# Attention scores on two row halves of TensorE: keys kept in two halves, q swapped per tile

## What was changed

`k_cols` no longer holds two heads side by side on 128 rows with all 2048 context rows. Its rows 0 to 63 hold the first 1024 context rows of every head, its rows 64 to 127 the other 1024. A product with the lower 64 rows and one with the upper 64 rows therefore need the q of the head on both: `q_cols` has it on one side, and `q_swap` gets the two sides of a tile's `q_cols` exchanged, by two transfers per tile. In the first stage `q_swap` is where ScalarE leaves the turned keys, and two transfers per tile place them in `k_cols`. The order of the context rows within a half changes with this, and `times_v` takes the rows of v in the same order.

```diff
-        k_cols = sb("k_cols", [P, PAIRS, TOKENS], BF16)
+        k_cols = sb("k_cols", [P, HEADS, HALF], BF16)
+        q_swap = [sb(f"q_swap{i}", [P, PAIRS, P], BF16) for i in range(2)]
...
+            def place_k(n):
+
+                g, u = n // (TILES // 2), n % 2
+                sp.wait_ge(s_ke, n + 1)
+                for e in range(2):
+                    sp.dma_start(k_cols[64 * g:64 * g + 64, e:HEADS:2, bass.ts(n % (TILES // 2), P)],
+                                 q_swap[u][64 * e:64 * e + 64, :, :]).then_inc(s_kd[u], 16)
+
+            def swap_q(t):
+
+                if t >= 2:
+                    sp.wait_ge(s_xs, 2 * HEADS * (t - 1))
+                for g in range(2):
+                    sp.dma_start(q_swap[t % 2][64 * g:64 * g + 64, :, :],
+                                 q_cols[64 - 64 * g:128 - 64 * g, :, bass.ts(t, P)]).then_inc(s_qx[t % 2], 16)
+
+            for n in range(2, TILES + 4):
+                if n < TILES:
+                    tile_in(n, n % 2)
+                if n >= 4:
+                    place_k(n - 4)
+            sp.wait_ge(s_qe, TILES)
+            for u in range(2):
+                sp.wait_ge(s_kd[u], 32 * TILES // 2)
+                swap_q(u)
...
+                    if s == 1 and t >= 1 and real(t + 1):
+                        swap_q(t + 1)
...
-            def store_k(n):
+            def store_k(n, u):
                 act.wait_ge(s_kt, n + 1)
-                act.activation(k_cols[:, :, bass.ts(n, P)], OB[:, :].bitcast(BF16).rearrange(
+                if not isinstance(n, int) or n >= 2:
+                    act.wait_ge(s_kd[u], 16 * (n - u))
+                act.activation(q_swap[u][:, :, :], OB[:, :].bitcast(BF16).rearrange(
                     "p (j n) -> p j n", j=PAIRS), ACT.Copy).then_inc(s_ke, 1)
...
             def scores(U, half):
 
                 t, s = U // HEADS, U % HEADS
-                rows = slice(64 * (s % 2), 64 * (s % 2) + 64)
+                if s == 0 and half == 0:
+                    pe.wait_ge(s_qx[t % 2], 32 * (t // 2 + 1))
                 wait(pe, s_mr, 2 * U + half - 1)
-                for b in range(2):
-                    a = HALF * half + 512 * b
-                    last = pe.matmul(X[half][:, bass.ts(b, 512)], q_cols[rows, s // 2, bass.ts(t, P)],
-                                     k_cols[rows, s // 2, a:a + 512], start=True, stop=True)
+                for g in range(2):
+                    rows = slice(64 * g, 64 * g + 64)
+                    q = q_cols[rows, s // 2, bass.ts(t, P)] if g == s % 2 else q_swap[t % 2][rows, s // 2, :]
+                    last = pe.matmul(X[half][:, bass.ts(g, 512)], q, k_cols[rows, s, bass.ts(half, 512)],
+                                     start=True, stop=True)
                 last.then_inc(s_xs, 1)
...
                 for k in range(KTH):
-                    kt = KTH * half + k
+                    kt = KTH * (k // 4) + 4 * half + k % 4
...
             pe.wait_ge(s_qe, TILES)
-            pe.wait_ge(s_ke, TILES)
+            for u in range(2):
+                pe.wait_ge(s_kd[u], 32 * TILES // 2)
```

More of the change, by code:

```diff
@@ L211, in build @@
         s_ke = sem("k_cols_stored")
+        s_kd = [sem(f"k_cols_placed{u}") for u in range(2)]
+        s_qx = [sem(f"q_halves_swapped{i}") for i in range(2)]
         s_vi = sem("v_ints_made")
@@ L542, in stage_a @@
                     store_q(n - 2)
-                    store_k(n - 2)
+                    store_k(n - 2, u)
             copy_turned(0, 0)
@@ L557, in _ @@
                 store_q(n)
-                store_k(n)
+                store_k(n, n % 2)
             def exp_row(t, s):
@@ L918, in times_v @@
                 for k in range(KTH):
-                    kt = KTH * half + k
+                    kt = KTH * (k // 4) + 4 * half + k % 4
                     last = pe.matmul(OB[:, HD * s:HD * s + HD], PT[slot][:, k, :],
-                                     v_rows[:, kt, HD * s:HD * s + HD], start=(s == 0 and kt == 0),
-                                     stop=(kt == KT - 1), skip_group_check=True)
+                                     v_rows[:, kt, HD * s:HD * s + HD], start=(s == 0 and half == 0 and k == 0),
+                                     stop=(half == 1 and k == KTH - 1), skip_group_check=True)
                 last.then_inc(s_pv, 1)
```

## The program it belongs to

```python
q = (x @ Wq + bq).reshape(1, B * N, H, hd)            # x is layer-normed, B * N = 2048, H = 16, hd = 16
kv = (cond @ Wkv + bkv).reshape(1, -1, 2, H, hd)
k, v = (kv[:, :, 0], kv[:, :, 1])
q = jnp.transpose(q * scale, (0, 2, 1, 3))
...
q = _fq_sym(q, axis=-1)
k = _fq_sym(k, axis=-1)
v = _fq_sym(v, axis=2)
attn = jnp.einsum('bhqd,bhkd->bhqk', q, k)
attn = jax.nn.softmax(attn.astype(jnp.float32), axis=-1)
attn = _fq_unsigned(attn, axis=-1)
out = jnp.einsum('bhqk,bhkd->bhqd', attn, v)
out = jnp.transpose(out, (0, 2, 1, 3)).reshape(B, N, C)
return out @ Wp + bp
```

## The kernel as it stood

| | before |
|---|---|
| time, median of 3 | 1041.71 us (1041.19 to 1043.28) |
| profiled execution, its own time | 1042.96 us |
| span of the profile | 1041.2 us |
| TensorE matmul busy | 970.1 us, 93% |
| TensorE weight load busy | 515.2 us, 49% |
| VectorE busy | 800.3 us, 77% |
| ScalarE busy | 727.7 us, 70% |
| GpSimd busy | 386.1 us, 37% |

### Profiler output for the unedited kernel

How to read it: one execution, slowest core, us unless ns; L and a number is a source line. 1 busy time by engine, 2 the same in 40 slices (tenths; PEclk the granted TensorE clock), 3 DMA queues, 4 the chain that set the end, 5 groups by cost and what they waited for, 6 DMA issues and landing times.

```text
span 1041.2 us, 21394 instructions
## 1 busy us (share of the span) xinstructions
PE 970.1 (93%) x7504; PEld 515.2 (49%) x7504; DVE 800.3 (77%) x1499; ACT 727.7 (70%) x932; POOL 386.1 (37%) x845
## 2 busy tenths in 40 slices
PE   3886679999999999999999999999999999999978
PEld 3775222345454545454544455454545454545455
DVE  5999668787888878787878787878787887878611
ACT  1555467687878777777778777877787878777722
POOL 4666101333333242433333334333333333242442
PEclk9998555699999999999999999999999999999999
DMA  5000699898999889989989898998899998898920
GB/s 162 27 29 0 235 202 177 155 172 154 162 153 166 159 161 155 162 159 161 158 160 163 158 164 149 166 157 159 156 165 155 162 158 157 161 153 164 163 46 11
DMA packets 554786, 151.95 MB, mean 146 GB/s; under 512 B 542400, under 2 KB 554176, under 8 KB 554176
## 3 DMA queue, kind: packets, MB, share of 16 engines
q1 hardware_dynamic: 554688, 150.68, 80.1%
HBM read 14.30 MB, written 2.10 MB: 16 GB/s over the span
## 4 chain that ended last, share of the span: by engine, by line
PE 74%; DVE 5%; issue 4%; DMA 3%; ACT 1%; POOL 1%; SPq 0%; DVEq 0%; ACTq 0%; POOLq 0%
PE X L906 23%; PE OB L1003 12%; PE OB L920 12%; PE FU L974 11%; PE FG L966 9%; DVE x_all L736 4%; PE FT L990 2%; DMA PT<-early 2%; PE FT L938 2%; DMA PT<-E 2%; PE FT L955 1%; ACT early L568 1%; PE FT L948 1%; ACT E L568 0%; PE FT L930 0%
## 5 line engine op out<-in xcount | busy, mean ns | idle before, releaser
L736 DVE CUSTOM_DVE_ANT_0 x_all<-X,zero,mx 128x1024 f32<-128x1024 f32 x256 | 328.4, 1283 | 97.1 <-PE X L906 80.0
L906 PE MATMUL X<-k_cols,q_cols 64*128 64x512 bf16 x1024 | 331.2, 406 | 18.3 <-DVE mx L736 14.6
L736 DVE CUSTOM_DVE_ANT_0 x_all<-X,zero 128x1024 f32<-128x1024 f32 x256 | 311.6, 1217 | 15.4 <-ACT early L568 12.7
L568 ACT ACTIVATE E<-x_all,bias,s_all 128x2048 uint16<-128x2048 f32 x128 | 267.8, 2092 | 69.1 <-POOL bias L484 57.9
L568 ACT ACTIVATE early<-x_all,bias,s_all 128x2048 uint16<-128x2048 f32 x128 | 267.7, 2091 | 49.5 <-POOL bias L484 36.7
L920 PEld LDWEIGHTS OB<-v_rows,PT 128*128 128x128 f16 x4096 | 138.6, 97 | 242.8 <-issue 204.5
L484 POOL TENSOR_SCALAR bias<-mx,nsq_all 128x1 f32<-128x1 f32 x256 | 67.1, 262 | 487.0 <-DVE mx L736 482.4
L920 PE MATMUL OB<-v_rows,PT 128*128 128x16 bf16 x4096 | 184.2, 171 | 10.4 <-DMA PT<-E 7.0
L1003 PE MATMUL OB<-d_w,h_cols 128*128 128x256 f32 (+1 forms) x544 | 152.8, 398 | 0.0
L906 PEld LDWEIGHTS X<-k_cols,q_cols 64*128 64x128 bf16 x1024 | 58.7, 95 | 170.6 <-issue 94.0
L974 PE MATMUL FU<-gu_w,xn_t 128*128 128x352 f32 x384 | 138.1, 482 | 3.1 <-DVE h_rows L792 3.1
(11 more groups left out here) (111 smaller groups left out, 724.9 us busy)
## 6 DMA issues: line engine op xcount, KB each, us to landing
PT<-E SPq DMA_TRANSPOSE x256, 3.3
PT<-early SPq DMA_TRANSPOSE x256, 3.3
d_w<-in_w_down SPq DMA_DIRECT2D x1, 2176.0 KB, 17.0
gu_w<-in_w_gate SPq DMA_DIRECT2D x2, 1056.0 KB, 7.1
gu_w<-in_w_up SPq DMA_DIRECT2D x2, 1056.0 KB, 9.2
x_all<-in_x SPq DMA_DIRECT2D x4, 512.0 KB, 7.3
gu_w<-in_ctx SPq DMA_DIRECT2D x16, 128.0 KB, 2.1
xr<-in_x SPq DMA_DIRECT2D x16, 128.0 KB, 2.7
```

The source lines that it names most:

```text
L568: act.activation(E[U % 4][:, :], S[U % 2], ACT.Exp, bias=bias[:, U % 4:U % 4 + 1], scale=s_all[:, t, s:s + 1], accum_out=acc_all[:, t, s:s ...
L736: dve.tensor_tensor_reduce(out=S[U % 2][:, HALF * half:HALF * (half + 1)], in0=X[half][:, :], in1=zero[:, :].broadcast_to([P, HALF]), scal ...
L906: last = pe.matmul(X[half][:, bass.ts(b, 512)], q_cols[rows, s // 2, bass.ts(t, P)], k_cols[rows, s // 2, a:a + 512], start=True, stop=True)
```

## Timing with the edit

Run time went down by 5.5%.

The changed kernel takes 985.94 us (median of 4 runs, 983.47 to 987.19) against 1042.49 us for the kernel before in the same set of runs: a ratio of 0.9451, 95% interval 0.9432 to 0.9470, so 5.5% faster.

What follows compares the result with a forecast made beforehand. The prediction took TensorE to set the time from 200 us on, busy 197.67 of 200 us. From 1042 us it took off 71 for overlapped score products and added 5 for transfers, sum 976; it predicted 974 us, 948 to 1006.

Steps and rivals of the forecast that it cites:

- the sum of the forecast: Whole kernel: 1042 - 71 + 5 = 976 us, from the main-stage gain and the one-time cost.
- The main cause: Score products of a half: on different rows, into different banks, they run side by side, saving about 0.4 us per unit.
- That the products overlap: Score products on TensorE: an assumption, nine in ten, that two on different rows run at once, costing little more than one.
- TensorE's need of 2.97 us per unit: Main stage: with the overlap TensorE would need about 2.97 us per unit, where a unit took 3.43 us.
- What reaches the end: Main stage: not all of TensorE's saving arrives; 0.31 us over some 230 units, 71 us gained.
- the 3.12 us: Main stage: time taken per unit after the change, above TensorE's need of about 2.97 us.
- Reading the DMA engines' busy share as no hard limit: Main stage: busy share gives 3.1 us per unit, but units ran at 2.76 us with engines at 0.98 to 1.00.
- The one-time cost: Between last k_cols copy and first scores: placing keys and swapping q, two transfers at 2.1 us each, about 5 us once.
- The side that did not come: Score products still serialised by matmul order: only 5 us and added transfers left, about 1048 us; slower 0.09.

## Afterwards

### Why the prediction was right: the overlap came as forecast, with a slightly dearer unit

The forecast was 974 us, between 948 and 1006; the median is 985.9 us, 57 us below the 1042.5 us of before, where the sum of the forecast, 976 us, had 66. A unit below is one head of one tile of 128 tokens, and a tile is 16 units.

**The main cause.** The two score products of a half now use different 64 rows of the array and run at the same time. Before, the pair of 512-column products took 0.60 us; now both start at 501.01 us in the trace and each takes 0.39 us, and the next product follows 0.32 us after their start, where it followed 0.53 to 0.54 us after. That is 0.44 us per unit off TensorE, and a tile fell from 54.78 to 50.61 us. That this makes the whole gain is shown by two runs. With the other 64 rows for the second product as the only edit of the kernel before, and no transfer added, the kernel took 977.6 us against 1044.1. With all the transfers of the change and both products on the same rows it took 1047.6 us, and a tile took 54.80 us as before (54.78).

**That the products overlap** was the assumption, given nine chances in ten, and it holds. The Trainium skill, "TensorE: Matmul & The Clock Gate", in "What picks the tile position" and "Measured speedup vs the span model", takes the row tile from the operands' start partitions and puts the span of a pack at one product plus about 4 ns per further tile. This case's trace agrees: the starts of the two lie at most 0.01 us apart in the rows from 500 to 512 us, and the pair takes 0.39 us where a single product took 0.38.

**TensorE's need of 2.97 us per unit.** It was busy 0.95 of 3.16 us, which is 3.01. Two readings in the forecast were off by a hair and change nothing: its rows have the next product 0.54 us after the start of the pair, not 0.53, and 197.67 us over 58.25 units, less 0.4 us, are 2.99 us. Nor does it say why it names 974 us after a sum of 976.

**What reaches the end** was the step that was somewhat mis-sized, and the 3.12 us were chosen, not worked out. The forecast had 3.12 us per unit after, 0.31 us less than before, over some 230 units. The trace has 3.16 us per unit, 50.61 us per tile against 54.78, which is 0.26 us per unit. In the profiled executions it comes to 62.5 us instead of 71, counted from the first half of scores that VectorE keeps to the end. The reason given, that not all of TensorE's saving gets through, was sound: 7.0 us of products per tile became 4.2 us of time. What holds the rest is no single engine's work. With half of the gate product left out, 3.6 us less per tile for TensorE, a tile came out 0.2 us shorter at most at the full clock; half the bytes of the transposes brought 0.34 us; 2.1 us off VectorE's copies brought 0.3 us; and the last two together brought 0.94 us. In the trace of the changed kernel TensorE's idle time, 2.5 us per tile, is for the most part waiting until VectorE has read a score bank, 14.6 of 20.4 us from 400 to 800 us; no run tests whether more banks or less work for ScalarE would shorten it. Reading the DMA engines' busy share as no hard limit was also right: it was 1.04 in the main stage, and a tile stayed at 50.3 us when it was 0.52.

**The one-time cost** was put at 5 us: placing the last keys and the first swaps of q ahead of the first scores. The first scores came 4.5 us later, so its size was right, but VectorE kept the first half only 3.0 us later. Half of the difference is the overlap itself: the first four score products kept TensorE for 0.97 us in place of 1.79. The other half is the turning of v's integers behind them, of which the last two sets took 0.62 to 0.63 us on TensorE in place of 1.03 to 1.06. TensorE's granted clock had risen towards its upper level there, a mean of 0.93 from 114 to 116 us after a stretch (111 to 114 us) at 0.50 in which it was busy 2.86 us, where before it was granted 0.50, its lower level, from 110 to 113 us. That half was not foreseen and is luck: with the same transfers and half of the gate product left out, which comes later, the same two sets took 1.04 and 1.06 us. With the transfers alone the whole kernel lost 0.38%, 4 us (interval 0.24 to 0.52%).

**The side that did not come**, a kernel of about 1048 us if the products did not overlap, is what the run with shared rows measured: 1047.6 us.

### What to carry to other kernels

Where a product needs 64 rows or fewer and TensorE is the limit, put neighbouring products on different row halves, with outputs in different banks as here (the same bank wasn't tried); laying out one operand in two halves and swapping the small one is cheap, here 8 us for a gain of 66. Expect to keep only part of what TensorE saves, here 4.2 of 7.0 us per tile, when the engines around it are already busy 77 to 80% of the time. After that, relieving one engine alone may bring little, as here; two runs with one relief each and one with both tell whether they share the waits.

### What the runs showed of the hardware that was not expected

Taking work off TensorE went along with a slower kernel. With 192 of its products left out it took 992.0 us, where the changed kernel took 985.9. TensorE was busy 182.10 of 200 us from 400 to 600 us, instead of 190.13, and its granted clock in that stretch was 0.95 instead of 1.00, as in this row of that run:

```profile
400.00:600.00 200.00, 182.10 (x1636) 99.51 (x1636) 173.48 (x316) 164.72 (x210) 78.20 (x181) 0.95 1.03 176
```

Between short falls to the lower level of 1.2 GHz (0.50 from 615 to 620 us) it stood at 2.4 GHz. Over twelve tiles the mean was 50.99 us per tile, and 50.44 where the clock stayed whole. Of the 9.0 us between the two profiled executions, 2.1 had come up before the first kept half, in a part where nothing was left out, 2.4 from there to the third tile and 4.5 over the twelve tiles. What makes the clock fall isn't shown: TensorE was busy 17.0 of the 20 us from 280 to 300 us, ahead of the fall near 305 us, and 17.4 of the 20 us from 640 to 660 us, where it didn't fall.

A DMA busy share near 1 did not mean that the transfers set the time: it was 0.91 at 159 GB/s before and 1.04 at 179 GB/s after, and cutting it to 0.52 moved a tile by 0.34 us, or by 0.8 us where VectorE had less to copy as well (50.49 to 49.67 us).
